# Routing columns carried through the value and output projections instead of a product of their own

## The edit

R1 and A1 columns are multiplied into the output projection once at the start (`wo.T`-turned products, column sums and bias in `t.wr`, `t.cs`, `t.bo`), and the value weights are widened by R1's 28 columns. The first phase then spills, per sample, n1's routing columns and the scale and shift that take them back to those of h (RX). The output phase loads them beside h, GpSimd restores and biases them, the widened output projection adds the attention's part, and VectorE scales and shifts them into routing values (RT). The stage `r` and the copy XF go. Besides, ScalarE's rounding of the output-phase weights moves behind the first exponentials, and the first sample's operands of the output phase are loaded into buffers of their own before the first phase ends, with fewer idle passes there.

```diff
+MW = M + GE
+HS = NT * GE
...
+        weights_loads += [(a["attn_wfv"][:, :, 0:M], ins["wa_v"]), (a["attn_wfv"][:, :, M:MW], ins["r1"][:, :, 0:GE]),
+                          (a["r1"][:, :, :], ins["r1"][:, :, 0:GE]),
+                          *((a["bo_col"][:, b:b + 1], ins["bo"][:, b * P:(b + 1) * P].rearrange("a n -> n a"))
+                            for b in range(2))]
...
+            act.wait_ge(out_turned, 1)
+            act.activation(a["wo_t"][:, :, :, :].rearrange("p b a d -> p (b a d)"), t.banks[3][:, :], ACT.Copy)\
+                .then_inc(out_taken, 1)
...
+            ve.wait_ge(routed, 1)
+            ve.tensor_copy(t.cs[:, :], t.banks[4][:, 2 * GE:3 * GE])
+            ve.tensor_copy(t.bo[:, M:MW], t.banks[4][:, 3 * GE:4 * GE])
+            out = t.banks[4][:, 0:2 * GE].rearrange("p (a g) -> p a g", a=2)
+            ve.tensor_copy(t.wr[:, 0, :, :], out).then_inc(route_high, 1)
+            ve.wait_ge(route_high, 1)
+            ve.tensor_tensor(t.wr[:, 1, :, :], out, t.wr[:, 0, :, :], ALU.subtract)
...
+            for b in range(2):
+                for c in range(2):
+                    mm = pe.transpose(t.banks[3][:, (b * 2 + c) * P:(b * 2 + c + 1) * P], a["wo"][:, c, b * P:(b + 1) * P],
+                                      t.ident[:, :])
+            mm.then_inc(out_turned, 1)
+            pe.wait_ge(sums_made, 2)
+            pe.wait_ge(out_taken, 1)
+            for n in range(4):
+                for b in range(2):
+                    own = a["wo_t"][:, b, n, :] if n < 2 else a["sums"][:, n - 2, b, :]
+                    mm = pe.matmul(t.banks[4][:, n * GE:(n + 1) * GE], own, a["r1"][:, b, :],
+                                   start=(b == 0), stop=(b == 1), skip_group_check=True)
+            mm.then_inc(routed, 1)
...
+            def store_rx(x):
+                sy.wait_ge(xn_made.sem, xn_made.upto(x))
+                sy.wait_ge(free["v"].sem, free["v"].upto(x))
+                sy.dma_start(spill.rx[bass.ds(x.s, 1)].rearrange("n p k -> p (n k)"), RX[:, x.par, :])\
+                    .then_inc(rx_stored[x.par], 16)
...
+                if x.s == 35:
+                    sy.wait_ge(pq_stored[0], 16)
+                    sy.dma_start(t.pq_first[:, :, :].rearrange("p c m -> p (c m)"),
+                                 spill.pq[0:1].rearrange("n p k -> p (n k)")).then_inc(t.semaphore("b_pq_loaded0"), 16)
+                    sy.wait_ge(solver.stored[0], 16)
+                    sy.dma_start(t.yl_first[:, :, :], spill.y[0:HA * slots, :].rearrange("(q p) r -> p q r", p=P))\
+                        .then_inc(t.semaphore("b_y_loaded0"), 16)
...
-                    mm = product(pe, ring.bank("v", i)[:, 0:M],
+                    mm = product(pe, ring.bank("v", i)[:, 0:MW],
...
+                for i in range(NT):
+                    act.activation(RX[:, x.par, HS + i:HS + i + 1], RS[:, 2, 2 + i:3 + i], ACT.Copy,
+                                   scale=RS[:, 0, 2 + i:3 + i])
+                act.activation(RX[:, x.par, HS + NT:HS + 2 * NT], RS[:, 4, 2:2 + NT], ACT.Copy)
...
                     act.activation(VA[:, x.par, i, :, 0:DA], ring.bank("v", i)[:, 0:M].rearrange("p (h d) -> p h d", h=HA),
-                                   ACT.Copy).then_inc(free["v"].sem, 1)
+                                   ACT.Copy)
+                    act.activation(RX[:, x.par, i * GE:(i + 1) * GE], ring.bank("v", i)[:, M:MW], ACT.Copy)\
+                        .then_inc(free["v"].sem, 1)
...
-                pipeline(act, [(2, exp_k), (2, exp_q), (5, kernels_k), (4, norm2), (3, norm1), (5, take_turned(act)), (4, take_xt),
-                               (5, kernels_q), (4, take("ak")), (4, take("aq")), (4, take_v), (0, split_x), (2, high_weights)],
+                pipeline(act, [(2, exp_k), (2, exp_q), (2, high_weights), (5, kernels_k), (4, norm2), (3, norm1), (5, take_turned(act)), (4, take_xt),
+                               (5, kernels_q), (4, take("ak")), (4, take("aq")), (4, take_v), (0, split_x)],
...
-                 + [("r", 0, 1), ("y", 2, 2), ("g1", 0, 1)])
+                 + [("y", 2, 2), ("g1", 0, 1)])
...
-        FILL_PASSES = {("o", 0): 6, ("ot", 0): 4, ("w", 0): 1, ("xt", 0): 9, ("g1", 0): 4} if slots == SMALL else {}
+        FILL_PASSES = {("o", 0): 2, ("ot", 0): 4, ("w", 0): 1, ("xt", 0): 9, ("g1", 0): 4} if slots == SMALL else {}
...
-                    mm = product(pe, ring.bank("w", i)[:, 0:M],
+                    mm = product(pe, ring.bank("w", i)[:, 0:MW],
                                  [(OT[:, :, kc, i * P:(i + 1) * P], wo[:, :, kc, :]) for kc in range(2)], True, True)
                     mm.then_inc(ready["w"].sem, 1)
-                return step
-
-            def r(i):
-                def step(x):
-                    pe.wait_ge(free["xt"].sem, free["xt"].upto(x))
-                    ring.wait(pe, "r", i, x, ("xt",))
-                    for c in range(NT):
-                        for kc in range(2):
-                            mm = pe.matmul(ring.bank("r")[:, c * P:(c + 1) * P],
-                                           XF[:, kc, c * P:(c + 1) * P], r1[:, kc, :],
-                                           start=(kc == 0), stop=(kc == 1), skip_group_check=True)
-                    mm.then_inc(ready["r"].sem, 1)
                 return step
...
-                for i in range(2):
-                    if x.follows(1):
-                        act.wait_ge(ready["r"].sem, ready["r"].upto(x, back=1))
-                    act.activation(XF[:, i, :], ring.bank("xt", i)[:, 0:T], ACT.Copy).then_inc(xf_made.sem, 1)
...
             def add_bias(x):
-                po.wait_ge(h_loaded[x.par], dma_count(x))
+                po.wait_ge(h_loaded[x.par], 3 * dma_count(x))
                 po.wait_ge(free["ot"].sem, free["ot"].upto(x))
-                po.tensor_tensor(H[:, x.par, :, :], H[:, x.par, :, :], bo[:, :].unsqueeze(1).broadcast_to([P, NT, M]),
+                routes = H[:, x.par, :, M:MW]
+                po.tensor_tensor(routes, routes, HM[:, x.par, 0, :].unsqueeze(2).broadcast_to([P, NT, GE]), ALU.mult)\
+                    .then_inc(hr_made.sem, 1)
+                po.tensor_tensor(HC[:, :, :], t.cs[:, :].unsqueeze(1).broadcast_to([P, NT, GE]),
+                                 HM[:, x.par, 1, :].unsqueeze(2).broadcast_to([P, NT, GE]), ALU.mult)\
+                    .then_inc(hr_made.sem, 1)
+                po.wait_ge(hr_made.sem, hr_made.upto(x, 1))
+                po.tensor_tensor(routes, routes, HC[:, :, :], ALU.add).then_inc(hr_made.sem, 1)
+                po.wait_ge(hr_made.sem, hr_made.upto(x, 2))
+                po.tensor_tensor(H[:, x.par, :, :], H[:, x.par, :, :], bo[:, :].unsqueeze(1).broadcast_to([P, NT, MW]),
                                  ALU.add).then_inc(hb_made.sem, 1)
...
+            def routing(part):
+                def step(x):
+                    by_row = [RS[:, n, :].unsqueeze(2).broadcast_to([P, NT, GE]) for n in range(2)]
+                    if part == 0:
+                        ve.wait_ge(rs_made.sem, rs_made.upto(x))
+                        ve.tensor_tensor(RC[:, :, :], t.cs[:, :].unsqueeze(1).broadcast_to([P, NT, GE]), by_row[1],
+                                         ALU.mult).then_inc(rt_made.sem, 1)
+                        ve.tensor_tensor(RT[:, :, :], H2[:, x.par, :, M:MW], by_row[0], ALU.mult).then_inc(rt_made.sem, 1)
+                    else:
+                        ve.wait_ge(rt_made.sem, rt_made.upto(x, 1))
+                        ve.tensor_tensor(RT[:, :, :], RT[:, :, :], RC[:, :, :], ALU.add).then_inc(rt_made.sem, 1)
+                return step
...
-                     + [hid[7]] + beside[0] + [(1, low_xt)] + beside[1]
+                     + [(1, routing(0)), hid[7], (1, routing(1))] + beside[0] + [(1, low_xt)] + beside[1]
```

More of the change, by code:

```diff
@@ L172, in landmark_tables @@
                  (iota[:, :], ins["iota"].broadcast_to([NL, T]))]
-        a = t.systems | {"attn_wf" + n: sb("attn_wf" + n, [P, 2, M]) for n in "qkv"}
+        a = t.systems | {"attn_wf" + n: sb("attn_wf" + n, [P, 2, MW if n == "v" else M]) for n in "qkv"}
         a |= {"mask8": sb("mask8", [P, 2, L // 4], I32), "maskf": sb("maskf", [P, 2, L]),
@@ L177, in landmark_tables @@
               "tok_both": sb("tok_both", [C + 2, 3 * C + M]), "tok_round": sb("tok_round", [C + 2, 3 * C + M], FR),
-              "but_one": sb("but_one", [P, 1])}
+              "but_one": sb("but_one", [P, 1]),
+              "wo": sb("wo_whole", [P, 2, M]), "wo_t": sb("wo_turned", [P, 2, 2, P]), "bo_col": sb("bo_column", [P, 2]),
+              "r1": sb("r1_whole", [P, 2, GE]), "sums": sb("sums", [P, 2, 2, P])}
         plain = {"ow": "ow", "ew": "w_bias", "mask8": "mask",
-                 "attn_bq": "bq", "attn_bk": "bk", "attn_wfq": "wa_q", "attn_wfk": "wa_k", "attn_wfv": "wa_v"}
+                 "attn_bq": "bq", "attn_bk": "bk", "attn_wfq": "wa_q", "attn_wfk": "wa_k", "wo": "wo"}
```

(118 more changed lines are left out.)

11 lines of the change are left out of this document (4 added, 7 removed).

## What the kernel has to compute

```
h   = LN(aft(x) @ out_w + out_b + x) * ln_g + ln_b      # token mixer, 256 tokens
h   = concat(h, txt)                                     # 384 tokens
n1  = LN(h);  q, k, v = n1 @ Wq.T + bq, n1 @ Wk.T + bk, n1 @ Wv.T + bv
o   = landmark_attention(q, k, v)                        # 16 heads, solve per head
h2  = h + o @ Wo.T + bo
n2  = LN(h2)
ffn: gates = softmax(n2 @ R1);  z = n2 @ A1              # 3 experts of rank 8
     hidden = relu(n2 @ W1 + b1 + (z * gates) @ B1 / 8)  # 1024 wide
     the same again with W2, A2, B2, R2
out = h2 + ffn
```

## Where the time went without the edit

| | before |
|---|---|
| median of three executions | 1679.52 us |
| profiled execution, its own time | 1677.83 us |
| its span in the trace | 1676.0 us |
| TensorE matmuls busy | 1595.6 us (95%) |
| VectorE busy | 1350.8 us (81%) |
| ScalarE busy | 852.7 us (51%) |
| GpSimd busy | 406.4 us (24%) |
| DMA, mean over the span | 56 GB/s |

### One profiled run, no edit

The page is one execution under the profiler, slowest core; times in us unless marked ns, Lnnn a source line. Parts: engine busy times, 40 slices in busy tenths (PEclk is TensorE's granted clock), DMA queues, the critical chain, the costliest instruction groups (busy, mean ns, idle before and its releaser), DMA issues.

```text
span 1676.0 us, 34951 instructions
## 1 busy us (share of the span) xinstructions
PE 1595.6 (95%) x10830; PEld 1549.7 (92%) x10830; DVE 1350.8 (81%) x4774; ACT 852.7 (51%) x1776; POOL 406.4 (24%) x534
## 2 busy tenths in 40 slices
PE   3699999999999999997899999999999999999997
PEld 2589999999999999987799999999999999999996
DVE  3689888899999999985788888888888876767673
ACT  2377777877777777865233333333333333233331
POOL 1444344443444344443110101011010101101010
PEclk9999999999999999999999999999999999999998
DMA  5222222212222222011111111010111101111010
GB/s 131 80 61 72 72 71 71 60 56 67 71 77 71 71 71 69 28 54 45 54 30 58 40 57 57 29 57 29 61 51 35 57 29 61 33 53 58 29 39 21
DMA packets 73663, 93.70 MB, mean 56 GB/s; under 512 B 32318, under 2 KB 51712, under 8 KB 73568
## 3 DMA queue, kind: packets, MB, share of 16 engines
q1 hardware_dynamic: 71328, 90.76, 18.7%
q10 hardware_dynamic: 2240, 1.95, 0.4%
HBM read 53.30 MB, written 39.39 MB: 55 GB/s over the span
## 4 chain that ended last, share of the span: by engine, by line
PE 50%; DVE 1%; ACT 0%; issue 0%; POOL 0%; DVEq 0%; POOLq 0%
PE bank L414 38%; PE bank L1646 3%; PE bank L1599 3%; PE bank L1587 2%; PE bank L1619 2%; PE bank L1632 1%; PE bank L1665 1%; DVE b_o L1780 0%; POOL b_h L1761 0%; DVE b_zt L1824 0%; ACT b_xn L1729 0%; DVE b_nr L1776 0%; DVE v_pr L1265 0%; DVE b_h L1834 0%; DVE b_zg L1892 0%
## 5 line engine op out<-in xcount | busy, mean ns | idle before, releaser
L414 PE MATMUL bank<-w,b_hid 128*128 128x284 f32 x2304 | 324.1, 297 | 0.0
L414 PE MATMUL bank<-b_xt,w 128*128 128x384 f32 x1536 | 318.0, 342 | 0.0
L414 PEld LDWEIGHTS bank<-w,b_hid 128*128 128x128 f32 x2304 | 309.2, 189 | 0.0
L414 PEld LDWEIGHTS bank<-b_xt,w 128*128 128x128 f32 x1536 | 268.5, 189 | 0.0
L1720 ACT ACTIVATE b_hid<-bank 128x384 fp32r<-128x384 f32 x256 | 125.9, 492 | 258.7 <-PE bank L1646 258.7
L1761 POOL TENSOR_TENSOR b_h<-b_h,bo 128x768 f32<-128x768 f32 x32 | 59.5, 1860 | 604.5 <-DVE b_ot L1808 604.5
L1798 DVE SCALAR_TENSOR_TENSOR b_hid<-bank,b_hid 128x384 fp32r<-128x384 f32 x256 | 142.3, 556 | 29.1 <-ACT b_hid L1720 27.7
L694 PE MATMUL bank<-a_ew,a_ek 128*128 128x256 f32 x512 | 119.4, 387 | 8.2 <-ACT a_ek L840 8.2
L694 PEld LDWEIGHTS bank<-a_ew,a_ek 128*128 128x128 f32 x512 | 97.1, 194 | 21.8 <-ACT a_ek L840 9.0
L946 POOL TENSOR_TENSOR a_h<-a_h,a_ln_g 128x256 f32<-128x256 f32 x64 | 58.7, 937 | 215.3 <-ACT a_h L854 215.3
L1036 DVE RECIPROCAL a_de<-a_de 128x256 f32<-128x256 f32 x64 | 107.4, 1720 | 0.1
(11 more groups left out here) (215 smaller groups left out, 3848.3 us busy)
## 6 DMA issues: line engine op xcount, KB each, us to landing
a_x<-in_x SPq DMA_DIRECT2D x64, 256.0 KB, 4.4
h_spill<-a_h SPq DMA_DIRECT2D x32, 384.0 KB, 3.5
pq_spill<-a_pq SPq DMA_DIRECT2D x32, 384.0 KB, 3.5
b_pq<-pq_spill SPq DMA_DIRECT2D x32, 384.0 KB, 3.5
b_h<-h_spill SPq DMA_DIRECT2D x32, 384.0 KB, 3.9
out<-b_out SPq DMA_DIRECT2D x32, 384.0 KB, 2.6
a_h<-in_txt SPq DMA_DIRECT2D x32, 128.0 KB, 2.1
a_pk<-in_w SPq DMA_DIRECT2D x1, 568.0 KB, 3.7
```

What stands on the lines that cost most here:

```text
L414: mm = pe.matmul(out, a, b, start=start and n == 0, stop=stop and n == len(passes) - 1)
```

## Forecast, written ahead of the run

TensorE was taken to bound the kernel from 800 us on and to be nearly full before. 1679.5 - 29.1 (TensorE net) + 2 (new waits) + 4 (start) - 4 (phase change) = 1652 us, range 1643 to 1668.

## Measured

Faster: a run takes 0.96% less time than it did.

The kernel after the change takes 1663.06 us (four executions, 1660.96 to 1664.63) against 1679.40 us before (the three executions above and a fourth); the ratio is 0.9904 with a 95% interval of 0.9892 to 0.9915. That is faster by 16 us, where 27.5 us were forecast (1679.5 to 1652). The profiled execution has a span of 1661.3 us, 14.7 us less than before.

A forecast was written before the change was run, and what follows sets the result against it.

The forecast's parts named there:

- The product's price: Output phase, TensorE: removing the separate routing product, twelve matmul records of 1.34 us per sample, saves 42.9 us.
- The 28 columns: Value and output projections, TensorE: 36 wider passes per sample, about 12 ns each, cost 13.8 us in both phases together.
- VectorE's slack: Output phase: VectorE, busy 251 of 300 us, takes three small added operations in its slack, at no cost in time.
- ScalarE's seven operations per sample in the first phase: First phase: tiny operations of about 0.2 us, 45 us in all, nearly all hidden by slack; 2 us of new waits.
- The way to slower: First phase: ScalarE's seven operations feed TensorE in order, so all show, +45 us, about 1695 us; slower given chance 0.05.
- The start: Start of the kernel: more loads, transposes, a copy and sixteen small products (3.5 us), partly beside the old tail: +4 us.
- The phase change: Between the phases: four idle passes go, 1.9 us, and two loads wait no longer: -4 us.

## Afterwards

### Why the prediction was right in kind and too hopeful by 11 us

The main cause of the gain is that the routing product left TensorE, which sets the pace of the output phase. With six idle products of the same shape put back in its place the kernel took 1689.2 us in place of 1663.1. What kept the gain at 16 us is a new wait, in every sample, of TensorE for the gated routing values: with VectorE's softmax moved ahead of its divisions, and nothing else changed, the kernel took 1646.0 us. Point by point:

- **The product's price.** It was put at 1.34 us per sample, 42.9 us in all. The trace has 1.26 us from its start to the start of the next group, 40.3 us over 32 samples. Right.
- **The 28 columns.** Put at 12 ns a pass and 13.8 us in both phases. The first phase's period rose from 22.15 to 22.34 us, and the kernel with the idle products has an output period 0.20 us above that of before: 0.2 x 64 = 12.8 us. The busy time of the passes themselves rose by 6.5 us in the value projection (79.4 to 85.9) and 7.2 us in the output projection (78.7 to 85.9). Right.
- **VectorE's slack.** The step that failed: the output phase "gains three small VectorE operations, which its slack takes". VectorE was busy 251 of 300 us, and that share was read as room. But the room lay elsewhere in the sample. The routing product had been 1.26 us of work for TensorE between the attention output and the transposes of the gated values. Without it, a group of 24 passes of about 3.2 us was left beside three divisions, a softmax by way of ScalarE and the gating on VectorE, in that order. Before the change the gated values were there 0.97 us ahead of the transposes; 1.26 us less work on TensorE was more than this margin. TensorE came to wait 14.1 us by the list of waits, and 0.58 us per sample by the period (26.04 us, and 25.46 with the softmax first): 17 us over the kernel. The wider and the new operations on VectorE were not to blame: from the first division to the gated values it took 4.25 us before and 4.26 after, and the move that cured the wait took no work away.
- **ScalarE's seven operations per sample in the first phase.** Put at 45 us of busy time, hidden by ScalarE's slack but for 2 us of waits. They took 21.5 + 21.2 + 6.1 = 48.8 us, and the first phase's period rose by the columns' 0.2 us alone. The way to slower, that all of them would show in TensorE's time, did not come about.
- **The start.** Put at +4 us. The longer preparation delayed the first exponentials by 3.8 us, as forecast. In the working of that term two errors cancel: the prediction counted sixteen small products of two records at 0.11 us a record, 3.5 us. The code has eight, with sixteen records, and these started 0.21 us apart, 3.4 us in all. What the sum left out is the second part of the change: the rounding of the weights, behind the first exponentials, runs while ScalarE would wait. By sample 3 the kernel had gained 9.3 us. With the rounding alone put back, it took 1675.1 us, 12 us more. No run separates what the rounding on ScalarE's path cost from VectorE's operations held up beside GpSimd (below) and from a stretch of 17 us in which this run's granted clock was at its lower level. This missed gain hid most of the missed loss.
- **The phase change.** The first loads of the output phase, moved ahead, and four idle passes fewer were put at -4 us; the trace has +2.7. The first products do start 2.1 us earlier (795.36 in place of 797.47), but the divisions behind them begin at 798.59 us, before the change at 798.36: VectorE first goes through steps of the solver. TensorE then waits 2.5 us, and the granted clock is 0.66 in the mean between 800 and 805 us, where it had been 1.00, so some of the work behind runs at 1.2 GHz. Between 815 and 825 us it is 0.66 and then 0.68 in the two halves, where before only the second had 0.66. With the first loads and the idle passes as before, the kernel took 1661.2 us. That the two together bought nothing is shown; whether they cost a microsecond or two is not, since the ranges overlap.

So two terms were missing with opposite signs, about 17 us of wait and 9 to 12 us of gain at the start, and one had the wrong sign. That the time fell inside the range (1643 to 1668 us) is in part luck: with the wait and without the gain at the start it was 1675.1 us, outside. The reason given for the gain, a product taken off TensorE for 28 columns, is right without luck.

### What to carry to other kernels

Work taken off the engine that bounds a stage may have been the cover for a chain on another engine: before the price of a job is booked as gain, measure the chain that runs beside it, and by how much its result is ready ahead of its use. Here that margin was 0.97 us, the job 1.26 us, and the wait followed. VectorE's busy share, 251 of 300 us, did not show it; its order within a sample did. And when an operand becomes ready earlier, its consumer has to be moved up as well: the routing values were there long before the softmax took them. An earlier load was worth nothing here, where the engine behind it was still busy with something else.

### What was not expected of the hardware

Tiny VectorE operations lasted until a GpSimd operation beside them ended. During the rounding of the weights before the change, two executions of a line that takes 0.16 us in the median took 1.61 and 2.73 us (VectorE, then GpSimd):

```profile
56.02 1.61 DVE L401 TENSOR_TENSOR a_rs<-a_rs 128x5 f32<-128x5 f32 x1
...
59.21 2.73 DVE L401 TENSOR_TENSOR a_rs<-a_rs 128x5 f32<-128x5 f32 x1
```

```profile
55.27 2.34 POOL L997 TENSOR_TENSOR w<-a_pq,w 128x1024 fp32r<-128x1024 f32 x1
...
59.03 2.88 POOL L995 TENSOR_TENSOR lora_b<-a_xn,lora_b 32x1280 fp32r<-32x1280 f32 x1
```

Both end within 0.1 us of the GpSimd operation that had begun before them (57.63 and 57.61, 61.94 and 61.91 us). In the changed kernel the same subtractions on GpSimd fall in part beside VectorE's long reciprocals, and the one tiny operation that was stretched beside them took 1.20 us (0.17 in the median). The 12 us that the kernel lost with the rounding put back contain this cost (there the same line took 1.61 and 2.74 us); how much of them it is, no run shows. The Trainium skill, "SBUF — State Buffer", section "SBUF: two separate sides", says of the port pair to this on-chip memory that the two engines share: of a VectorE operation with two inputs there and a GpSimd operation that reads there, the one that starts first holds the pair for its whole instruction, and the other blocks. By that rule these two executions block, since both inputs of their line lie there, and the trace agrees.

A wait that the list of waits gives as 0.30 us delayed the next job by 0.46, since the list counts from the end of the last pass, and the records of passes overlap (0.29 us long, 0.13 us apart). Between 830 and 1600 us the list has 9.3 us in 29 samples, 0.32 us each; without the wait the period was 0.58 us shorter.
